# First node pass with its second product two steps and its norm three steps behind, loads further ahead, and the edges' fields taken in two parts

## The edit

In the node pass the second product (TensorE), its bias, square and square sum now belong to the step two back instead of one back; inverse and norm to the step three back, and on VectorE they come first in the step. SyncE's stores stand further behind its loads (2 and 5 steps instead of 1 and 3). In the relational pass the fields are prepared in two parts, the columns of the first 73 groups and of the other 25, each after its own gathers; the attributes are now taken before `fields_ready` is raised. GpSimd waits for the second `src_ready` before group 73.

```diff
+        SPLIT = Q * 3 // 4
 # SyncE, N1
-                        now, copy, old = behind(g, 0), behind(g, 1), behind(g, 3)
+                        now, copy, old = behind(g, 0), behind(g, 2), behind(g, 5)
...
-                    steps(sp, 3, do)
+                    steps(sp, 5, do)
 # GpSimd
-                    in_offset=bass.IndirectOffsetOnAxis(ap=hI[:, t:t + 1], axis=0)).then_inc(pay_in, 16)
+                    in_offset=bass.IndirectOffsetOnAxis(ap=hI[:, t:t + 1], axis=0)
+                ).then_inc(pay_in if t < SPLIT * G else rest_in, 16)
...
+                        if n == SPLIT:
+                            pool.wait_ge(src_ready, 2)
                         gather("z_in", lambda k, n=n: XR[n % 4][:, k, :], XC[:, :], srcI, n)
 # VectorE, N1
-                        now, old = behind(g, 0), behind(g, 1)
-                        if old:
-                            after("d_made", old.n + 1)
-                            after("normed", old.n - 1)
-                            sig(vec.tensor_tensor(sR[old.r % 2][:, :, :], tmp8(bank[2]), bc_k(b2c[:, :], 8), ALU.add),
-                                "d_biased")
-                            sq_sum(old, tmp8(ST[old.r % 2]))
+                        now, d_at, old = behind(g, 0), behind(g, 2), behind(g, 3)
                         if now:
                             free("xc_out", now)
                             sig(vec.tensor_copy(XCt[now.r % 2][:, :, D], slotN[:, bass.ds(now.n * 8, 8)]), "slots_put")
-                            lift(now, bank[1], ht[now.r % 2], b1, lambda: after("d_made", now.n - 1))
                         if old:
                             invert(old, 8, ["normed"])
                             row_norm(old, tmp8(hout[old.r]), lambda: free("kept", old))
-
-                    steps(dve, 1, do)
+                        if d_at:
+                            after("d_made", d_at.n + 1)
+                            after("normed", d_at.n - 1)
+                            sig(vec.tensor_tensor(sR[d_at.r % 2][:, :, :], tmp8(bank[2]), bc_k(b2c[:, :], 8), ALU.add),
+                                "d_biased")
+                        if now:
+                            lift(now, bank[1], ht[now.r % 2], b1, lambda: after("d_made", now.n - 1))
+                        if d_at:
+                            sq_sum(d_at, tmp8(ST[d_at.r % 2]))
+
+                    steps(dve, 3, do)
 # VectorE, R1: own() and mix() get the bounds a_, b_ of the columns and act on these alone
-                    dve.wait_ge(pay_in, 16 * T)
...
-                    own(srcF.unsqueeze(2), 0, 1)
-                    link(vec.tensor_copy(srcI, srcF))
-                    dve.sem_inc(src_ready, 1)
-                    own(part[5].unsqueeze(2), 1, 1)
-                    for r in range(R):
-                        link(vec.tensor_scalar(onehot[:, :, r], part[5], float(r), None, ALU.is_equal))
...
-                    mix(coef1, cf1)
-                    own(wgt.unsqueeze(2), 2, 1)
+                    for a_, b_, landed, n_cols in ((0, SPLIT * G, pay_in, SPLIT * G), (SPLIT * G, T, rest_in, T - SPLIT * G)):
+                        dve.wait_ge(landed, 16 * n_cols)
+                        link(vec.tensor_tensor(part[4][:, a_:b_], pg[:, a_:b_, 0, F - 1], dstB[:, a_:b_], ALU.not_equal))
+                        link(vec.tensor_tensor(dup[:, a_:b_], part[4][:, a_:b_], dup[:, a_:b_], ALU.max))
+                        link(vec.tensor_scalar(part[4][:, a_:b_], dup[:, a_:b_], -1.0, 1.0, ALU.mult, ALU.add))
+                        own(srcF[:, a_:b_].unsqueeze(2), 0, 1, a_, b_)
+                        link(vec.tensor_copy(srcI[:, a_:b_], srcF[:, a_:b_]))
+                        dve.sem_inc(src_ready, 1)
+                        own(part[5][:, a_:b_].unsqueeze(2), 1, 1, a_, b_)
+                        for r in range(R):
+                            link(vec.tensor_scalar(onehot[:, a_:b_, r], part[5][:, a_:b_], float(r), None, ALU.is_equal))
+                        mix(coef1, cf1, a_, b_)
+                        own(wgt[:, a_:b_].unsqueeze(2), 2, 1, a_, b_)
+                        own(attr[:, a_:b_, :], 3, R, a_, b_)
                     dve.sem_inc(fields_ready, 1)
-                    own(attr[:, :, :], 3, R)
 # ScalarE, N1
-                        now, old = behind(g, 0), behind(g, 1)
+                        now, old = behind(g, 0), behind(g, 2)
...
-                    steps(act, 1, do)
+                    steps(act, 2, do)
 # TensorE, N1
-                        now, old = behind(g, 0), behind(g, 1)
+                        now, old = behind(g, 0), behind(g, 2)
...
-                    steps(pe, 1, do)
+                    steps(pe, 2, do)
```

More of the change, by code:

```diff
@@ L422, in build @@
         pay_in = sem("pay_in")
+        rest_in = sem("rest_in")
         fields_ready = sem("fields_ready")
@@ L1155, in do @@
                             row_norm(old, tmp8(hout[old.r]), lambda: free("kept", old))
-                    steps(dve, 1, do)
-                elif kind == "R1":
-                    dve.wait_ge(pay_in, 16 * T)
[L1161 to L1171, removed]
-                    own(srcF.unsqueeze(2), 0, 1)
-                    link(vec.tensor_copy(srcI, srcF))
-                    dve.sem_inc(src_ready, 1)
-                    own(part[5].unsqueeze(2), 1, 1)
-                    for r in range(R):
-                        link(vec.tensor_scalar(onehot[:, :, r], part[5], float(r), None, ALU.is_equal))
-                    def mix(coef, cf):
@@ new lines, in _, with own, mix @@
+                    steps(dve, 3, do)
+                elif kind == "R1":
+                    def own(t, f, m, a_, b_):
+                        two, n_ = pg[:, a_:b_, :, f:f + m], b_ - a_
+                        link(vec.tensor_tensor(two[:, :, 1, :], two[:, :, 1, :],
+                                               dup[:, a_:b_].unsqueeze(2).to_broadcast([P, n_, m]), ALU.mult),
+                             vec.tensor_tensor(two[:, :, 0, :], two[:, :, 0, :],
+                                               part[4][:, a_:b_].unsqueeze(2).to_broadcast([P, n_, m]), ALU.mult))
+                        link(vec.tensor_tensor(t, two[:, :, 0, :], two[:, :, 1, :], ALU.add))
+                    def mix(coef, cf, a_, b_):
@@ L1183, in mix @@
                                 if r == 0:
-                                    ins = vec.tensor_scalar(coef[:, :, b], onehot[:, :, 0], cf[:, 0, b:b + 1], None, ALU.mult)
-                                else:
-                                    ins = vec.scalar_tensor_tensor(out=coef[:, :, b], in0=onehot[:, :, r],
-                                                                   scalar=cf[:, r, b:b + 1], in1=coef[:, :, b],
+                                    ins = vec.tensor_scalar(coef[:, a_:b_, b], onehot[:, a_:b_, 0], cf[:, 0, b:b + 1], None,
+                                                            ALU.mult)
+                                else:
+                                    ins = vec.scalar_tensor_tensor(out=coef[:, a_:b_, b], in0=onehot[:, a_:b_, r],
+                                                                   scalar=cf[:, r, b:b + 1], in1=coef[:, a_:b_, b],
                                                                    op0=ALU.mult, op1=ALU.add)
@@ L1227, in _ @@
                     dve.wait_ge(zeroed, 16 * (2 + len(A)))
-                    mix(coef2, cf2)
+                    mix(coef2, cf2, 0, T)
                     link(vec.tensor_tensor(coef3[:, :, :], coef3[:, :, :], wgt.unsqueeze(2).to_broadcast([P, T, R]),
```

## What the kernel has to compute

```python
def _rel_graph_conv(h, src, dst, etype, basis, coeff, loop_w, bias):
    W = jnp.einsum('rb,bio->rio', coeff, basis)
    XW = jnp.einsum('ni,rio->rno', h, W)
    m = XW[etype, src]
    agg = jax.ops.segment_sum(m, dst, num_segments=h.shape[0])
    return agg + h @ loop_w + bias
h = _rel_graph_conv(x, src, dst, etype, basis1, coeff1, loop_w1, bias1)
h = jax.nn.leaky_relu(h)
h = _rel_graph_conv(h, src, dst, etype, basis2, coeff2, loop_w2, bias2)
...
x = _layernorm(x + _L0_gnn_ref(...))
```

## Baseline

| what | us |
|---|---|
| median of 3 runs | 7943.63 |
| range | 7932.5 to 7958.56 |
| the profiled execution | 7924.67 (span 7922.9) |
| busy: TensorE / VectorE / ScalarE / GpSimd | 6009.7 / 4929.2 / 2467.9 / 5063.3 |

### One profiled run, no edit

How to read it: one execution, slowest core, us unless ns; L and a number is a source line. 1 busy time by engine, 2 the same in 40 slices (tenths; PEclk the granted TensorE clock), 3 DMA queues, 4 the chain that set the end, 5 groups by cost and what they waited for, 6 DMA issues and landing times. The chain is left out here.

```text
span 7922.9 us, 130568 instructions
## 1 busy us (share of the span) xinstructions
PE 6009.7 (76%) x32320; PEld 4002.8 (51%) x32320; DVE 4929.2 (62%) x10236; ACT 2467.9 (31%) x5341; POOL 5063.3 (64%) x4778
## 2 busy tenths in 40 slices
PE   5666588677666888888677777779978997988544
PEld 1244466555554433433355555556766675555433
DVE  9855766666664766666577777723423335999444
ACT  0044211011111555555354545422222221222232
POOL 0477277677775788888776666445545554555577
PEclk9799755688887999999898889889989998999555
DMA  4055333355554556555565555458858786555343
GB/s 162 15 165 168 96 74 76 74 115 113 118 114 93 111 107 109 109 104 107 95 161 158 151 157 151 147 117 180 185 135 174 177 180 122 145 146 139 101 126 105
DMA packets 780727, 1006.83 MB, mean 127 GB/s; under 512 B 198210, under 2 KB 410306, under 8 KB 780318
## 3 DMA queue, kind: packets, MB, share of 16 engines
q1 hardware_dynamic: 577322, 829.04, 32.6%
q0 software_dynamic: 195936, 147.78, 20.0%
q10 hardware_dynamic: 7316, 28.33, 0.9%
HBM read 640.09 MB, written 364.49 MB: 127 GB/s over the span
## 5 line engine op out<-in xcount | busy, mean ns | idle before, releaser
L722 POOL DMA_INDIRECT Z<-A,csrcI x1960 | 1966.4, 1003 | 1043.3 <-PE bank L1957 515.0
L756 POOL DMA_INDIRECT A<-sums,tgtI x392 | 642.5, 1639 | 145.5 <-issue 117.6
L706 POOL DMA_INDIRECT big<-pay,hI x392 | 390.4, 996 | 397.9 <-DVEq L933 268.4
L722 POOL DMA_INDIRECT Z<-A,srcI x392 | 424.9, 1084 | 252.2 <-DVE sR L1350 151.5
L1957 PEld LDWEIGHTS bank<-ident,Z 128*128 128x128 f32 x3136 | 461.4, 211 | 230.2 <-issue 230.2
L722 POOL DMA_INDIRECT aux<-XC,srcI x392 | 398.4, 1016 | 243.1 <-issue 105.4
L1955 PE MATMUL bank<-cin,wna 128*128 128x512 f32 x588 | 350.6, 681 | 187.8 <-DMA Z<-A,csrcI 59.9
L722 POOL DMA_INDIRECT Z<-A,UI x392 | 407.8, 1040 | 119.5 <-issue 119.5
L1092 DVE TENSOR_TENSOR aux<-wide,coef 128x512 f32<-128x512 f32 x392 | 252.2, 685 | 371.9 <-PE wide L1935 370.9
L775 POOL DMA_INDIRECT out_x<-sums,dstI x391 | 389.6, 996 | 132.1 <-issue 118.9
L722 POOL DMA_INDIRECT big<-in_x,UI x392 | 387.7, 989 | 119.4 <-issue 119.4
(11 more groups left out here) (406 smaller groups left out, 14817.3 us busy)
## 6 DMA issues: line engine op xcount, KB each, us to landing
rows<-lrow SPq DMA_DIRECT2D x392, 256.0 KB
A<-sums SPq DMA_DIRECT2D x588, 128.0 KB, 3.4
Z<-A SPq DMA_DIRECT2D x588, 128.0 KB
Z<-A,csrcI POOLq DMA_INDIRECT x1960
XC<-big SPq DMA_DIRECT2D x97, 260.0 KB, 2.0
A<-coef ACTq DMA_DIRECT2D x1, 25088.0 KB
X1s<-hout SPq DMA_DIRECT2D x98, 256.0 KB
rows<-srow SPq DMA_DIRECT2D x98, 256.0 KB
```

The source lines that it names most:

```text
L706: pool.indirect_dma_start(out=pg[:, t, :, :].rearrange("p e f -> p (e f)"), out_offset=None, in_=pay[:, :], in_offset=bass.IndirectOffsetO ...
L722: pool.indirect_dma_start(out=dst(k), out_offset=None, in_=table, in_offset=bass.IndirectOffsetOnAxis(ap=index[:, n * G + k:n * G + k + 1] ...
L756: pool.indirect_dma_start(out=A3[:, :], out_offset=bass.IndirectOffsetOnAxis(ap=tgtI[:, m * G + k:m * G + k + 1], axis=0), in_=sums[m % 4] ...
```

## On the chip

Run time stayed within half a per cent, down by 0.34%.

| | before | after |
|---|---|---|
| median of 20 runs, us | 7951.53 | 7928.12 |
| ratio after / before, 95% interval | | 0.9966 (0.9955 to 0.9977) |
| node pass, mean step, us | 5.02 | 4.58 |
| last norm of the node pass ends | 884.30 | 843.68 |
| from there to the fifth group's gather | 58.59 | 70.02 |

The change made the kernel faster by 0.34% by the ratio, some 27 us of 7951; the two medians lie 23.4 us apart. The mean step is taken from the first to the last biased product, 97 steps: (880.9 - 394.2) / 97 before, (840.3 - 396.4) / 97 after. The relational pass's last gather starts 31.4 us earlier (1434.79 - 1403.44).

The account below looks back on a forecast made before the run. The prediction took a ring of VectorE and ScalarE to bound the node pass and GpSimd's gathers the relational pass. 41 us less in the node pass and 10 more in the fields gave 7943.6 - 31 = 7912 us, range 7888 to 7940.

Parts of the forecast that it names:

- a new ring: Node pass: ease still behind square, the next biased product behind the norm three steps back; 4.55 us a step, 0.42 less.
- 1.93 us until ease ends: Node pass step: time from the biased product's start to the end of ease, 1.93 us, taken from the old trace.
- 0.7 for the leaky unit: Node pass step: the leaky unit occupies VectorE for some 0.7 us after ease ends.
- 1.99 for the rest: Node pass step: square sum, root, reciprocal and norm together take 1.99 us, as in the pass's last step.
- the ring opens fully: Node pass rival: TensorE's roughly 3.5 us pace the steps and some 110 us go; no chance of its own given.
- Its way to slower: Root's round trip keeps the node step at 4.95 us, split fields cost 15 us: 7959 us; slower had chance 0.05.
- 5 us for more and shorter instructions: Fields, between last norm and fifth gather: twice as many, shorter instructions add 5 us.
- 5 us for TensorE's later start: Fields, before the fifth gather: TensorE starts only when the attributes are done too, adding 5 us.
- Nothing, as predicted: Fields in two parts hide nothing: payload gathers end near 794 us, so the node pass still decides.
- 41 us less in the node pass: Node pass: 0.42 us less a step, about 41 us over 98 steps.
- 31 less at the end of the relational pass: Relational pass, paced by GpSimd's gathers: its end and the kernel's move by 41 - 10 = 31 us.
- A gain of over 0.3%: Whole kernel: faster by over 0.3% with chance 0.62, within 0.3% 0.33, slower 0.05.

## Afterwards

### Why the prediction was right

**The main cause.** VectorE and ScalarE wait for each other in a ring in the first node pass, and TensorE's second product stood in that ring; by the change it fell out. Before, VectorE waited 1.31 us a step for it ahead of the biased product (65.6 us in 50 steps); after, that wait is gone from the trace. A step fell from 5.02 to 4.58 us in the mean, and the pass ended 40.6 us earlier (884.30 to 843.68 us). With the node pass changed alone, the kernel took 0.9955 (0.9938 to 0.9973) of its time before. The greater distance of the second product and the new order of VectorE's instructions came together in it and were not run apart.

**The step's length.** The prediction worked out a new ring from the old trace, biased product, square, ease (ScalarE's half of the leaky unit), leaky unit, square sum, root, reciprocal, norm, and made it 4.55 us. A steady step measured 4.51 us, and in the trace every one of these operations starts when the one ahead of it ends. So the mechanism was right; that the number is so near is in part luck. The prediction's terms, 1.93 us until ease ends, 0.7 for the leaky unit and 1.99 for the rest, add up to 4.62 and not to 4.55, which would have made the gain 34 us and not 41. The measured step is shorter than that because an operation of VectorE can start before the listed end of the one ahead: the square sum came 0.67 us after the leaky unit's start, which is listed with 0.75, and the next biased product 0.60 us after the norm's, which is listed with 0.69.

That the gain was only 0.44 us a step, though TensorE is busy for some 3.5 us a step, comes from the order: the square sum stood behind the leaky unit, which waits for ScalarE, and the next norm stood behind the square sum's root. With just these two instructions, square sum and leaky unit, exchanged, the step fell to 3.63 us and the kernel to 0.9865 (0.9843 to 0.9887) of its time before. The prediction had named as a rival that the ring opens fully and TensorE's 3.5 us pace the step, and held the order of VectorE's instructions against it. That was right: with the stages at these distances, the order of two instructions decides it. Its way to slower, that the root's round trip holds the step at 4.95 us, did not come: VectorE waited some 0.3 us a step for the root (23.2 us in 77 waits).

**The loads.** With the stores put further behind the loads and nothing else, the kernel took 1.0005 (0.9993 to 1.0018) of its time. TensorE's waits for the loads in the profile before were real (61.8 us in 50 steps), but mostly ended before the leaky unit, which TensorE needs next: without them it waited 83.1 us for that instead of 13.0.

**The fields in two parts.** Predicted as 5 us for more and shorter instructions and 5 us for TensorE's later start, 10 in all, it cost 11.4: from the last norm's end to the fifth gather 70.0 us instead of 58.6. The sum was nearly right, the shares were not, and that the two errors cancel is luck. VectorE's preparation of the fields took 64.0 us instead of 55.0 (846.33 to 910.35 after, 886.95 to 941.94 before), so more instructions cost 9 us; TensorE's start behind the attributes cost some 2.4 (the gather followed 3.35 us after VectorE was through, 0.95 before). Lines of the timeline before, the preparation's first instruction, its 28 multiply-adds, and the first instruction behind it:

```profile
886.95 1.13 DVE L1161 TENSOR_TENSOR aux<-big,dstB 128x392 f32<-128x392 f32 x1 [2.65 <-DMA X1s<-hout]
...
903.64 24.51 DVE L1186 SCALAR_TENSOR_TENSOR coef<-coef,cf 128x392 f32<-128x392 f32 x28
...
941.94 0.17 DVE L1215 CAST csrcI<-aux 128x4 int32<-128x4 f32 x1
```

The 28 multiply-adds of 392 columns took 24.51 us; cut in two they took 19.30 for 292 columns and 9.47 for 100. From the last two, an instruction costs (19.30 - 9.47) / 28 / 192 = 1.83 ns a column and 0.155 us whatever its length; for 392 columns that makes 24.4 us, near the 24.51 measured. The preparation has 56 instructions of VectorE more than before, and by an estimate that gives all of them the multiply-add's fixed cost, 56 x 0.155 = 8.7 us. The Trainium skill says the same in kind, in "VectorE: DVE Perf Modes", section "The TRN2 errata — SBUF-src ops pay a fixed extra latency per instruction": what such instructions take beyond their specification is a fixed cost for each instruction and not a constant factor. The trace agrees so far as it shows a fixed 0.155 us for this strided form; what the specification would be, no run here shows.

**What the split hid.** Nothing, as predicted: the payload's last gather started at 804 us, the node pass ended at 844, and the second part never waited. Alone, the split made the kernel slower, 1.0019 (1.0008 to 1.0031). Only with square sum and leaky unit exchanged, where the pass ended at 749 us, did the second part wait for the payload, for 10.7 us, after the first part had been taken meanwhile. There the split should pay: in one part, the fields could have been begun only at 805.3 us, when the payload had landed, and with the 55.0 us of the preparation in one part and 0.95 to the gather, the fifth gather would have gone at about 861 us, where it went at 829.8. That is an estimate from these rows; the exchange with the fields in one part was not run.

**The sum.** Forecast were 41 us less in the node pass, 10 more in the fields, and so 31 less at the end of the relational pass, which GpSimd's gathers pace. Measured: 40.6 less, 11.4 more, so the fifth gather went 29.2 us earlier (942.89 to 913.70), and the pass's last gather 31.4 us earlier; the further 2.2 us fell within the pass, in nothing that the prediction had named. The time itself fell by 0.34% (0.23 to 0.45), some 27 us. The median, 7928.1 us, lies within the range of 7888 to 7940, 16 above the 7912 forecast: 8 of these because the kernel before has a median of 7951.5 over 20 runs, and not the 7943.6 of the first three, most of the rest because the medians fell by 23.4 and not by 31. A gain of over 0.3% had been given the best chance; as the measured interval holds 0.3% within it, the noise leaves open on which side the gain lies.

### What to carry to other kernels

When engines wait for each other in turn, write the step as a ring: for every operation what it stands behind on its own engine, and what it waits for, until the first operation comes again; the sum is the step, and busy shares don't show it. Moving a stage further behind takes out only the links that the data made; links made by the order of instructions on one engine stay, and an instruction that waits for another engine should stand behind those that could run meanwhile. A wait for a load in the profile costs nothing where the same engine must soon wait for something else that ends later, and cutting a preparation in two pays only where its data is waited for.

### What the runs showed that was not expected

The gain of the exchange was not expected when the change was predicted: 0.94 us a step, twice what the whole change gave, from two neighbouring instructions. With the change, the 1.27 us gap before the leaky unit on VectorE repeats in every step, and so does a wait of TensorE, the busiest engine, for ScalarE's move (95.2 us in 77 waits, 1.24 each). The Trainium skill's "Perfetto Trace Analysis", section "Optimization Strategy", says that consistent bubbles, the same gap repeating on the engine that should be saturated, can mean too little SBUF or PSUM for the next tile. Here they did not: with the buffers unchanged, the exchange took VectorE's gap away and cut TensorE's to 0.26 us (16.7 us in 65 waits).

With the new node pass the payload's gathers went slower: on GpSimd one took 1002 ns in the mean from 400 us to the end of the pass, 954 before, and the last started at 804 us instead of 793. With the node pass changed alone it was 1000 ns, with the loads alone 949. But with the leaky unit behind the square sum, where the pass is faster still, one took 969 ns and the last started at 802; so the speed of the pass does not decide it, and the cause stays open. It cost nothing until the pass was short enough to wait for them.
